# Graph layer 1: the difference folded into the products, the pair added on VectorE, and the own row added to its gated product by an accumulating DMA from GpSimd

**Trace summary.** The page is one execution under the profiler, slowest core; times in us unless marked ns, Lnnn a source line. Parts: engine busy times, 40 slices in busy tenths (PEclk is TensorE's granted clock), DMA queues, the critical chain, the costliest instruction groups (busy, mean ns, idle before and its releaser), DMA issues.

```text
span 1954.1 us, 50234 instructions
## 1 busy us (share of the span) xinstructions
PE 1703.4 (87%) x11764; PEld 1377.5 (70%) x11764; DVE 1601.5 (82%) x7668; ACT 1265.7 (65%) x3786; POOL 1339.8 (69%) x1620
## 2 busy tenths in 40 slices
PE   2345899940999999999999999699999999999996
PEld 1233455520888888888888888588888888888885
DVE  5988899991677777777777777599999999999997
ACT  0243466630566666666666666488888888888887
POOL 6200577799677777777777775578888888888883
PEclk9999999975999999999999999799999999999998
DMA  1000000000456666666665664444444444444442
GB/s 29 0 0 1 1 0 0 0 11 14 110 139 145 137 147 136 145 137 141 135 147 138 142 138 117 109 129 127 130 129 130 132 132 132 132 132 130 128 127 78
DMA packets 352596, 194.66 MB, mean 100 GB/s; under 512 B 29295, under 2 KB 344821, under 8 KB 352562
## 3 DMA queue, kind: packets, MB, share of 16 engines
q1 hardware_dynamic: 327474, 168.42, 33.8%
q0 software_dynamic: 25088, 25.85, 6.4%
HBM read 142.65 MB, written 77.10 MB: 112 GB/s over the span
## 4 chain that ended last, share of the span: by engine, by line
PE 63%; DVE 15%; ACT 8%; issue 7%; POOL 4%; DVEq 1%; DMA 1%; SPq 1%; ACTq 1%; POOLq 0%
PE psum L1640 8%; ACT sort_area L1943 6%; PE psum L1501 5%; PE psum L1725 5%; PE psum L1613 4%; PE psum L1654 4%; PE psum L1626 4%; PE psum L1629 4%; PE psum L1620 4%; PE psum L1718 4%; PE psum L1711 3%; POOL dinv L647 3%; DVE nat_area L1279 3%; DVE sort_area L1290 3%; DVE place_oh L851 2%
## 5 line engine op out<-in xcount | busy, mean ns | idle before, releaser
L686 POOL DMA_INDIRECT gx<-h_scratch,gidx x392 | 435.8, 1112 | 118.3 <-issue 97.5
L686 POOL DMA_INDIRECT gx<-in_x,gidx x392 | 400.2, 1021 | 122.9 <-issue 105.1
L1932 ACT ACTIVATE sort_area<-psum,gates 128x128 f32<-128x128 f32 x1176 | 313.8, 398 | 3.2
L1279 DVE SCALAR_TENSOR_TENSOR nat_area<-psum,vec 128x128 f16<-128x128 f32 x1176 | 255.5, 285 | 0.5 <-PE psum L1725 0.4
L638 POOL TENSOR_SCALAR src_oh<-iota,sort_s 128x128 f16<-128x128 f32 x200 | 126.5, 633 | 152.6 <-ACT sort_s L1812 152.6
L1738 PE MATMUL psum<-sort_area,ident 128*128 128x512 f32 x392 | 186.5, 599 | 6.5 <-ACT sort_area L1932 6.5
L1838 ACT ACTIVATE s1T<-psum 128x512 f32<-128x512 f32 x196 | 117.2, 598 | 70.9 <-PE psum L1629 52.0
L1711 PE MATMUL psum<-oh,gx 128*128 128x128 f32 x784 | 152.7, 277 | 3.6 <-DMA gx<-h_scratch,gidx 3.6
L1718 PE MATMUL psum<-own,h1g 128*128 128x128 f32 x784 | 152.6, 277 | 0.0
L1838 ACT ACTIVATE hd<-psum 128x512 f32<-128x512 f32 x98 | 58.5, 597 | 138.6 <-PE psum L1620 138.6
L1838 ACT ACTIVATE xT<-psum 128x512 f32<-128x512 f32 x147 | 95.4, 649 | 78.2 <-PE psum L1598 68.5
(11 more groups left out here) (398 smaller groups left out, 5006.6 us busy)
## 6 DMA issues: line engine op xcount, KB each, us to landing
h_scratch<-h2g SPq DMA_DIRECT2D x97, 258.0 KB
xg<-in_x SPq DMA_DIRECT2D x97, 256.0 KB
h_scratch<-h1g SPq DMA_DIRECT2D x97, 256.0 KB
h1g<-h_scratch SPq DMA_DIRECT2D x97, 256.0 KB
out<-sort_area SPq DMA_DIRECT2D x97, 256.0 KB
h2g<-h_scratch SPq DMA_DIRECT2D x49, 258.0 KB
locb<-rows_scratch SPq DMA_DIRECT2D x98, 128.0 KB
sort_area<-h_scratch SPq DMA_DIRECT2D x48, 258.0 KB
```

What stands on the lines that cost most here:

```text
L686: nc.gpsimd.indirect_dma_start(out=gx[:, s, t, 0:width], out_offset=None, in_=table, in_offset=bass.IndirectOffsetOnAxis(ap=gidx[:, s, t:t ...
L1279: last = v.scalar_tensor_tensor(dot_junk[:, k, t, :], bank(2 + 3 * s + k)[:, t * P:(t + 1) * P], 0.0, vec[:, k * D:(k + 1) * D], ALU.max, ...
L1932: last = a.activation(ay[:, k, t, :], bank(2 + 3 * s + k)[:, t * P:(t + 1) * P], ACT.Relu, scale=gates[:, k, t:t + 1])
```

**Timings so far.**

| what | value |
|---|---|
| time, median of 3 runs (lowest to highest) | 1955.48 us (1954.82 to 1958.91) |
| the profiled execution: its time, its span | 1955.86 us, 1954.1 us |
| busy: PE, PEld, DVE, ACT, POOL | 87%, 70%, 82%, 65%, 69% of the span |
| the same from 1500 to 1900 us, inside layer 1 | 97%, 81%, 95%, 85%, 81% |
| granted TensorE clock from 1500 to 1900 us | 1.00 of full speed |
| DMA share, bytes from 1500 to 1900 us | 0.49, 131 GB/s |

**Task.**

```python
h_hp = x @ W_hp.T + b_hp
H_hp = relu(h_hp - agg(h_hp))
H_lp = relu(agg(x @ W_lp.T + b_lp))
H_i  = relu(x @ W_i.T + b_i)
z = sigmoid(H_hp @ wlin_h + blin_h)[:, None] * H_hp \
  + sigmoid(H_lp @ wlin_l + blin_l)[:, None] * H_lp \
  + sigmoid(H_i  @ wlin_i + blin_i)[:, None] * H_i
out = layernorm(x + z)
```

**Patch.**

`uT` and its difference on VectorE go; TensorE takes the own rows and the sum by the same bank, the second with the negated weight `wh_neg`. The two products of `l1_pairs` go from TensorE; VectorE adds the pair instead. `l1_own` goes from VectorE to GpSimd, as a DMA with an add that writes into the own rows, and `l1_total` adds those. ScalarE's wait for the own sum becomes a wait for this DMA's landing, and so does VectorE's.

```diff
             def l1_load(g, s4):
-                    sp.wait_ge(own_rdy, g - 3)
+                    sp.wait_ge(res_rdy, g - 3)
...
 # GpSimd, l1_step: behind gathers(g + 3) and l1_rstds(g - 1)
+                l1_own(g, s4)
+
+            def l1_own(g, s4):
+                pool.wait_ge(ay2_rdy, g + 1)
+                if not isinstance(g, int):
+                    nc.gpsimd.tensor_tensor(spare[0:1, 4 + s4:5 + s4], ones[0:1, 0:1], ones[0:1, 0:1], ALU.add)
+                nc.gpsimd.dma_start(own_rows[s4][:, :, 0:D], ay[:, 2], accum_op=ALU.add).then_inc(own_rdy, 16)
...
 # VectorE
-            def l1_high(g):
-                dve.wait_ge(hT_sb, g + 1)
-                dve.wait_ge(yT_sb, g + 1)
-                if not (isinstance(g, int) and g == 0):
-                    dve.wait_ge(xh_ps, g)
-                v.tensor_tensor(uT[:], xT[0], bank(0).rearrange("p (t n) -> p t n", t=TG), ALU.subtract).then_inc(u_rdy, 1)
-            def l1_own(g, s4):
-                dve.wait_ge(ay2_rdy, g + 1)
-                v.tensor_tensor(own_sum[:, s4 % 2], ay[:, 2], own_rows[s4][:, :, 0:D], ALU.add).then_inc(own_rdy, 1)
-            def l1_total(g, s):
-                dve.wait_ge(pair_rdy, g + 1)
-                dve.wait_ge(own_rdy, g + 1)
+            def l1_pair(g, s):
                 if not (isinstance(g, int) and g < 2):
                     dve.wait_ge(out_rdy, g - 1)
-                v.tensor_tensor(total[s][:], bank(2 + 3 * s).rearrange("p (t n) -> p t n", t=TG), own_sum[:, s], ALU.add).then_inc(res_rdy, 1)
+                dve.wait_ge(ay_rdy, g + 1)
+                v.tensor_tensor(total[s][:], ay[:, 0], ay[:, 1], ALU.add).then_inc(pair_rdy, 1)
+            def l1_total(g, s4):
+                s = s4 % 2
+                dve.wait_ge(pair_rdy, g + 1)
+                dve.wait_ge(own_rdy, 16 * g + 16)
+                v.tensor_tensor(total[s][:], total[s][:], own_rows[s4][:, :, 0:D], ALU.add).then_inc(res_rdy, 1)
...
 # VectorE, l1_step
                 l1_gate_scale(g)
                 if before_it:
-                    l1_total(g - 1, 1 - s)
+                    l1_pair(g - 1, 1 - s)
                 l1_gate_bias(g)
-                if more:
-                    l1_high(g + 1)
+                if before_it:
+                    l1_total(g - 1, (s4 - 1) % 4)
...
                     l1_var(g - 1)
-                l1_own(g, s4)
...
 # TensorE
+            def l1_products(g, s):
+                pe.wait_ge(hT_sb, g + 1)
+                l1_product(g, s, 0, xT[0], wk[:, 0, :], None)
+                l1_product(g, s, 2, xT[0], wk[:, 2, :], xi_ps)
+                pe.wait_ge(yT_sb, g + 1)
+                l1_product(g, s, 1, s1T[:], wk[:, 1, :], xl_ps)
+                l1_product(g, s, 0, s1T[:], wh_neg[:], xh_ps, start=False)
-            def l1_pairs(g, s):
-                pe.wait_ge(ay_rdy, g + 1)
-                for k in range(2):
-                    last = mm(bank(2 + 3 * s), ident[:], ay[:, k].rearrange("p t n -> p (t n)"), start=(k == 0), stop=(k == 1))
-                last.then_inc(pair_rdy, 1)
...
 # ScalarE
             def l1_copyy(g):
-                    act.wait_ge(xl_ps, g)
+                    act.wait_ge(xh_ps, g)
             def l1_gated(g, s):
-                    act.wait_ge(own_rdy, g)
+                    act.wait_ge(own_rdy, 16 * g)
```

More of the change, by code:

```diff
@@ L96, in build @@
         wk_in = sb("wk_in", [P, 3, D])
+        wh_neg = sb("wh_neg", [P, D])
         own2 = sb("own2", [P, P])
@@ L189, in build @@
         rank_s = sb("rank_s", [P, 2, CB])
-        spare = sb("spare", [P, 5])
+        spare = sb("spare", [P, 8])
         badsum = sb("badsum", [P, 4])
@@ L221, in build @@
         accg = sb("accg", [P, TG, D])
-        uT = sort_area[:, 1024:1536].rearrange("p (t n) -> p t n", t=TG)
         ay = sort_area[:, 4096:5632].rearrange("p (k t n) -> p k t n", t=TG, k=3)
@@ L352, in build @@
         yT_sb = sem("l1_yT_copied")
-        u_rdy = sem("l1_uT_ready")
         xi_ps = sem("l1_own_products_ready")
@@ L784, in _ @@
             v.tensor_copy(wk[:], bank(5)[:, 0:3 * D].rearrange("p (k n) -> p k n", k=3))
+            v.tensor_scalar(wh_neg[:], bank(5)[:, 0:D], -1.0, None, ALU.mult)
             dve.wait_ge(wT_ps, 2)
@@ L1342, in l1_step @@
                 s = s4 % 2
-                more = not (whole and g + 1 >= NG)
                 before_it = not (whole and g == 0)
@@ L1369, in _ @@
             l1_indices(2, 0)
-            l1_high(0)
             for g in range(4):
@@ L1378, in _ @@
             l1_shift(NG - 2, 0)
-            l1_total(NG - 1, 1)
+            l1_pair(NG - 1, 1)
+            l1_total(NG - 1, (NG - 1) % 4)
             l1_stats(NG - 1, 1)
@@ L1707, in l1_sums @@
                     pe.wait_ge(yT_sb, g)
-                    pe.wait_ge(u_rdy, g)
                 for t in range(TG):
@@ L1719, in l1_sums, with l1_product @@
                 last.then_inc(yT_ps, 1)
-            def l1_product(g, s, k, src, done):
+            def l1_product(g, s, k, src, weight, done, start=True):
                 if not (isinstance(g, int) and g < 2):
@@ L1724, in l1_product @@
                 for t in range(TG):
-                    last = mm(bank(2 + 3 * s + k)[:, t * P:(t + 1) * P], src[:, t, :], wk[:, k, :], start=(t == 0), stop=True,
+                    last = mm(bank(2 + 3 * s + k)[:, t * P:(t + 1) * P], src[:, t, :], weight, start=(start and t == 0), stop=True,
                               skip_group_check=True)
-                last.then_inc(done, 1)
-            def l1_early(g, s):
+                if done is not None:
+                    last.then_inc(done, 1)
+            def l1_products(g, s):
                 pe.wait_ge(hT_sb, g + 1)
-                l1_product(g, s, 2, xT[0], xi_ps)
+                l1_product(g, s, 0, xT[0], wk[:, 0, :], None)
+                l1_product(g, s, 2, xT[0], wk[:, 2, :], xi_ps)
                 pe.wait_ge(yT_sb, g + 1)
-                l1_product(g, s, 1, s1T[:], xl_ps)
-            def l1_pairs(g, s):
-                pe.wait_ge(ay_rdy, g + 1)
-                for k in range(2):
-                    last = mm(bank(2 + 3 * s), ident[:], ay[:, k].rearrange("p t n -> p (t n)"), start=(k == 0), stop=(k == 1))
-                last.then_inc(pair_rdy, 1)
[L1741 to L1745, removed]
+                l1_product(g, s, 1, s1T[:], wk[:, 1, :], xl_ps)
+                l1_product(g, s, 0, s1T[:], wh_neg[:], xh_ps, start=False)
             def l1_step(g, s4, quarter, half, more=2):
@@ L1749, in l1_step @@
                 if more > 0:
-                    l1_early(g + 1, 1 - s)
-                    l1_high(g + 1, 1 - s)
+                    l1_products(g + 1, 1 - s)
                 if more > 1:
@@ L1754, in l1_step @@
                     l1_sums(g + 2, s, half)
-                l1_pairs(g, s)
             pe.wait_ge(own2_rdy, 1)
@@ L1759, in _ @@
             l1_sums(0, 0, None)
-            l1_early(0, 0)
+            l1_products(0, 0)
             l1_transposes(1, 1, None)
-            l1_high(0, 0)
             l1_sums(1, 1, None)
@@ L1770, in _ @@
                 l1_step(g, g % 4, None, None, 2 if g + 2 < NG else 1)
-            l1_pairs(NG - 1, 1)
         @block.scalar
@@ L1912, in l1_copyh @@
                     act.wait_ge(xi_ps, g)
-                    act.wait_ge(u_rdy, g)
                 copy4(xT[0], 1).then_inc(hT_sb, 1)
```

**Estimate beforehand.** Layer 1's round was taken as bound by GpSimd's stream (8.5 us) or the DMA landing's ring (8.5 to 9.5 us). At 8.9 us, 1.9 us more over 97 groups adds 184 us to 1955.5: 2140 us, range 2065 to 2270.

**After the run.** Slower: a run takes 7.9% more time than it did.

The changed kernel takes 2112.14 us (median of 4 runs, 2104.47 to 2112.88), the kernel before 1956.82 us (median of 4, with one run more than stood ahead of the prediction, 1954.82 to 1958.91). The ratio over the runs of both is 1.0786, with a 95% interval of 1.0762 to 1.081: 155 us slower. The profiled execution took 2112.04 us, with a span of 2110.3 us.

A forecast was written before the change was run, and what follows sets the result against it.

The forecast's parts named there:

- That GpSimd was full before: Layer 1: GpSimd's own stream fills a group's round of 7.01 us, with only 0.25 us waiting for VectorE.
- The stream's size: GpSimd in layer 1: 6.76 us plus small add 0.38 and DMA issue 1.4 make a round of 8.5 us.
- The ring over the landing: Layer 1: DMA landing (3 to 4 us), total, variance, power and next issue take 8.5 to 9.5 us.
- The sum: Layer 1's round taken as 8.9 us: 1.9 us more over 97 groups, 184 us on 1955.5 us.
- That the rest brings nothing: VectorE has 0.68 us less, TensorE's products are about even; neither shortens layer 1's round while GpSimd needs 7 us.
- The way to the other side: New issue fits GpSimd's gaps, data lands early, VectorE's 0.68 us gained over 97 groups: 1890 us; faster, chance 0.05.

**Why the prediction was right, and where its size was off.**

The forecast was 2140 us, between 2065 and 2270; 2112.14 us was measured. The main cause of the outcome is the accumulating DMA that adds the own row: with the own row added on VectorE again and all else of the change kept, the kernel took 1944.11 us, 168 us less. It costs in two ways. With one gather less for a group, so that mainly the wait for the landing is left, the kernel still took 2098.41 us, 154 us more than those 1944.11; with the DMA issued but read by nobody, so that only GpSimd's fuller stream is left, it took 2057.41 us, 113 us more.

- **That GpSimd was full before.** The prediction read GpSimd's round of 7.01 us off its timeline against its low busy share (69% of the span, 81% in layer 1), and held that an added issue would lengthen the round. That the added issue lengthens it holds. With an accumulating DMA issued at the same place, but read by nobody, the kernel took 2057.41 us, with a round of 8.22 us and GpSimd waiting for nothing; with one gather less for a group beside that same DMA it took 1945.0 us. That GpSimd's stream was what took the 7.07 us before is not shown: GpSimd waited 0.24 us for VectorE in each round there, and the chain of waits ran over TensorE, ScalarE and VectorE.
- **The stream's size.** The prediction put it at 8.5 us, with 1.4 us for the issue and 0.38 us for a small add. The issue took 1.3 us, though it has four runs to a partition, and there need be no gap of 0.3 us behind it: the next small add can start before it ends (1606.39 against 1606.77 us in the changed kernel). The rows named for that gap show 0.17 us; 0.30 us stand between the gathers. The stream by itself is 8.22 us, the mean of the run with the unread DMA; some 0.3 us of it are waits of the power for VectorE's additions, which the changed kernel does not have; its gathers take 1141 ns instead of 1050.
- **The ring over the landing.** This is the way from one issue over its landing, the total, the variance and the power to the next issue. The prediction put it at 8.5 to 9.5 us, with 3 to 4 us from the end of the issue to the landing. It is 8.46 us in the changed kernel's timeline and 8.50 us on average in the kernel with one gather less. There the landing comes 4.2 to 4.4 us after the issue starts, which is 2.9 to 3.1 us after it ends: the lower edge of the estimate. In the changed kernel's chain of waits from 1500 to 1530 us it comes after 4.28, 4.24 and once 4.81 us.
- **The sum.** This is the step that was mis-sized: 8.9 us were taken as the round, near the middle of a range that hung on a landing no row had shown, and 184 us came of it. The round went from 7.07 to 8.69 us, and 155 us were lost. That the sum lands so near owes something to luck: the ring by itself is 8.50 us, and the prediction took the longer of the two limits, not both together. The mean is above either limit alone; in some rounds the landing ends last and in others the gathers do, as the timeline of the changed kernel shows.
- **That the rest brings nothing.** The prediction held that the operation less on VectorE and the trade of products on TensorE, called about even, shorten nothing while GpSimd needs its 7 us. This step failed. The rest of the change without the DMA gained 11.5 us, 0.6%, and its round is 7.00 us; the trade is not even, as TensorE was busy 54 us less in it (1649.8 against 1703.4 us). The chain of waits in layer 1 then runs over VectorE, which is 97% busy from 1500 to 1900 us. With one gather less and the unread DMA the round is 7.00 us too.
- **The way to the other side.** The issue was to fit into GpSimd's gaps and the data to land early, for 1890 us. The run with the unread DMA and one gather less comes nearest to it, at 1945.0 us, though its own row is still added on VectorE, so the operation less was not tried by itself. It needs 1.3 us of GpSimd's time that the kernel doesn't have, and a landing that nobody waits for.

That the add is what makes the landing late is shown too: with one gather less for a group, the DMA with its add gave 2098.41 us and the same DMA without it 1971.26 us, with landings 4.3 and 2.83 us after the start of an issue that takes 1.31 and 0.84 us. The Trainium skill, "DMA: Bandwidth & Descriptors", section "Anatomy of one DMA — SWDGE (gpsimd) path", gives a DMA issued by GpSimd about 2.0 us plus its bytes divided by 436e3; for 256 KB that is an estimate of 2.6 us. The plain DMA's 2.83 us agrees within 0.25 us; the accumulating one's 4.3 us lies 1.7 us above it.

**What to carry to other kernels.**

An engine that issues DMAs can be all but full at 81% busy (GpSimd here, with 0.24 us of waiting in a round of 7.07): measure its round from one repeated instruction to the next, and see what ends its idle time, before giving it another issue. That it is full does not make it the limit: another engine can be as full, as VectorE was here. An add moved from an engine into a DMA is not free work: it costs GpSimd's issue, and the consumer of the sum waits for issue and landing, here 4.3 us for an addition that VectorE did in 0.68. Where two limits are nearly equal, taking one away brings little (14 and 55 us here, of 167 for both), so judge each by a run with both removed.

**What the runs showed of the hardware.**

The accumulating DMA of 256 KB loads the DMA engines well more than a plain one. These are GpSimd's DMA queue in the kernel with three gathers and the add, and in the one without the add:

```profile
q0 software_dynamic: 73696, 48.31, 16.4%
```

```profile
q0 software_dynamic: 29792, 48.31, 10.1%
```

The difference is 43904 packets, 448 for each of the 98 DMAs. 16.4% of 2093.4 us less 10.1% of 1970.9 us is 144 us, so by this pair the add costs 1.47 us of all 16 engines for each DMA. In the kernel with the unread DMA and three gathers the same 73696 packets take 16.8% of 1944.8 us, by which it is 1.30 us. The issue on GpSimd is longer too, 1.3 us against 0.84.

VectorE's additions from SBUF to SBUF lengthen GpSimd's power when they run at its start; an addition that starts while the power runs does not, and takes its usual time itself. From the timeline of the kernel with the unread DMA:

```profile
...
1501.81 0.69 DVE L1316 TENSOR_TENSOR hd<-hd,xg 128x512 f32<-128x512 f32 x1
...
1502.08 1.33 POOL L726 TENSOR_TENSOR rstd_o<-vare,minus_half 128x4 f32<-128x4 f32 x1
...
1510.20 1.05 POOL L726 TENSOR_TENSOR rstd_o<-vare,minus_half 128x4 f32<-128x4 f32 x1
...
1510.64 0.69 DVE L1310 TENSOR_TENSOR s2T<-sort_area 128x512 f32<-128x512 f32 x1 [1.26 <-ACT sort_area L1935]
...
1511.37 0.69 DVE L1316 TENSOR_TENSOR s2T<-s2T,xg 128x512 f32<-128x512 f32 x1
...
1511.42 1.29 POOL L745 DMA_DIRECT2D sort_area<-dT  x1
...
1518.34 1.61 POOL L726 TENSOR_TENSOR rstd_o<-vare,minus_half 128x4 f32<-128x4 f32 x1
1518.35 0.69 DVE L1316 TENSOR_TENSOR hd<-hd,xg 128x512 f32<-128x512 f32 x1
```

The power takes 1.05 us with no such addition at its start, 1.33 us when 0.42 us are left of one, and 1.61 us when 0.70 us are: both times 0.14 us less than what is left is added. In the last case the two start within 0.01 us of each other, so their order can't be read. The addition that starts at 1510.64, 0.44 us into a power, takes its usual 0.69 us. The power's median there is 1.34 us against 1.04 in the kernel before. The direct DMA's issue beside such an addition takes its usual 1.29 us. The Trainium skill, "SBUF — State Buffer", section "Who interferes with whom", says that a VectorE instruction with two SBUF inputs contends with a GpSimd instruction that reads SBUF. This trace agrees, with 1.05, 1.33 and 1.61 us. The Trainium skill, the same page, section "Summary: rules for kernel authors", says that of such a pair the second to start is blocked until the first finishes. That holds here, but for the 0.14 us, where the addition runs first; it does not where the power does, with the addition's 0.69 us. By the medians some 0.3 us of that kernel's round of 8.22 us are such waits.
